# Turning row maxima by element-wise DMA through device memory, and dividing the last group of heads on all partitions

### What does this kernel compute?

```python
# layer 0
scores = einsum('bhqd,bhkd->bhqk', Q, K) / sqrt(16)
attn = softmax(scores, axis=-1)
x = layernorm(x + (attn @ V) @ W_o.T + b_o)
# layer 1: layer norm first, weights rounded to -1, 0, 1 times their mean magnitude
q = layernorm(x) @ bit_quant(Wq).T + bq
probs = softmax(einsum('bqhd,bkhd->bhqk', q, k) / 4, axis=-1)
x = x + (probs @ v) @ bit_quant(Wo).T + bo
```

### What was edited?

For groups 1 to 15 (TURNED_BY_DMA) the two transposes, their bank of PSUM and the copy are gone. SyncE's queue issues two DMAs that write nm_parts element by element, transposed, into a tensor in device memory, waits until both have landed, and issues a third that reads the turned rows into q_stack. VectorE, before it overwrites a buffer of maxima, waits for those writes instead of the copy.

At the end, the last group's 64 rows x 256 queries are laid out as 128 partitions x 128 queries, and one reciprocal and one product divide them. The last output projection is split for it: the group before it (64 rows of attn) and the last group each have a product of their own, the latter with a copy of half of the output weights placed by a DMA into other partitions.

```diff
+    maxima = dram("maxima", (2, 2 * GH, HQ), kind="Internal")
...
         def place_max(eng, G):
             g, half = G % NG, unit_of(G) % 2
+            if G in TURNED_BY_DMA:
+                eng.wait_ge(max_split, G + 1)
+                if G >= 2:
+                    eng.wait_ge(max_placed[G % 2], (G // 2) * 16)
+                for qb in range(QB):
+                    eng.dma_start(maxima[G % 2, :, P * qb:P * qb + P].rearrange("n p -> p n"),
+                                  nm_parts[:, G % 2, qb].rearrange("p i k j -> p (i k j)").bitcast(F32),
+                                  allow_slow_non_contiguous=True).then_inc(max_kept, 16)
+                eng.wait_ge(max_kept, 16 * QB * (TURNED_BY_DMA.index(G) + 1))
+                eng.dma_start(q_stack[MAX_ROWS, 2 * g:2 * g + 2, HQ * half:HQ * half + HQ].bitcast(F32),
+                              maxima[G % 2]).then_inc(max_placed[G % 2], 16)
+                return
...
+            def last_heads(dst, first):
+                for qb in range(QB):
+                    mm = nc.tensor.matmul(dst[last_rows[qb], :], eye[:, first:P:2],
+                                          o_raw[:, (GROUPS - 1) % 2, P * qb:P * qb + P], start=True, stop=True)
+                return mm
+
+            def last_part(bank, qb):
+                pe.wait_ge(attn_ready[UNITS - 1, NC - 1], qb + 1)
+                nc.tensor.matmul(bank[:, 0:D], attn[0:P // 2, NC - 1, P * qb:P * qb + P], wo[0:P // 2, NL - 1, NC - 1, :],
+                                 start=False, stop=False).then_inc(parts_made, 1)
...
-            nc.tensor.matmul(last_values, eye[:, 0:P:2], o_raw[:, (GROUPS - 1) % 2, :], start=True, stop=True
-                             ).then_inc(last_moved, 1)
-            for bank, item in zip(banks, outs):
-                project_out(bank, item, NC - 1).then_inc(ring_full, 1)
+            last_heads(last_values, 0).then_inc(last_moved, 1)
...
+            for qb in range(QB):
+                last_part(banks[qb], qb)
...
+            for qb, bank in enumerate(banks):
+                right = wo[last_rows[0], NL - 1, NC - 1, :] if qb == 0 else wo_low
+                nc.tensor.matmul(bank[:, 0:D], last_attn[last_rows[qb], :], right, start=False, stop=True
+                                 ).then_inc(ring_full, 1)
...
             def divide_last():
-                rows, c = slice(P - GH * DH, P), NC - 1
                 dve.wait_ge(ring_full, NUMBER["dens",] + 1)
-                for qb in range(QB):
-                    qs = slice(P * qb, P * qb + P)
-                    nc.vector.reciprocal(dens[rows, c, qs], bank_of(("dens",))[rows, qs]).then_inc(last_inverted, 1)
-                    dve.wait_ge(last_moved, 1)
-                    dve.wait_ge(last_inverted, qb + 1)
-                    nc.vector.tensor_tensor(attn[rows, c, qs], last_values[:, qs], dens[rows, c, qs], ALU.mult
-                                            ).then_inc(attn_ready[UNITS - 1, c], 1)
+                dve.wait_ge(max_cleared[NL], 16)
+                nc.vector.reciprocal(last_inverse, bank_of(("dens",))[:, 0:P]).then_inc(last_inverted, 1)
+                dve.wait_ge(last_moved, 1)
+                dve.wait_ge(last_inverted, 1)
+                nc.vector.tensor_tensor(last_attn, last_values, last_inverse, ALU.mult
+                                        ).then_inc(attn_ready[UNITS - 1, NC - 1], 1)
```

More of the change, by code:

```diff
@@ L107 @@
 OUT_STEP = 14
+PARTS_AHEAD = 1
 AFTER_TILES = {('xnT', 0), ('o', 1, 1), ('k', 1, 0, 1), ('o', 2, 1), ('k', 1, 1, 0), ('xnT', 1), ('o', 2, 0), ('o', 0, 1), ('q1', 1), ('bo', 0)}
@@ L138 @@
 BY_VECTOR_KINDS = ("max", "gam", "bo", "dens", "sq0")
+TURNED_BY_DMA = tuple(range(1, GROUPS))
 TO_VECTOR = {('v', 1, 1), ('v', 1, 3)}
@@ L178, in plan_items @@
     for G in range(1, GROUPS):
-        side[KB * G - MAXT_LEAD[G - 1]].append(("maxT", G))
+        if G not in TURNED_BY_DMA:
+            side[KB * G - MAXT_LEAD[G - 1]].append(("maxT", G))
     for n, item in enumerate([("k", 1, c, kh) for c in range(NC) for kh in range(KH)]):
@@ L309, in build_program @@
         ln0 = bcast_rows[:, NL:2 * NL, :]
-        last_values = ps[P - GH * DH:P, 0, 0, 0:HQ]
+        last_values = ps[:, 0, 0, 0:P]
+        last_inverse, last_attn = (zeros[:, P * n:P * n + P] for n in range(2))
+        last_rows = [slice(P // QB * (QB - 1 - qb), P // QB * (QB - qb)) for qb in range(QB)]
+        wo_low = rows[0:P // 2, 0, :]
         raw_ctx = probs[:, 0:KH, :].rearrange("p k (c n) -> p k c n", c=NC)
@@ L360, in build_program @@
         max_split = sem("max_split")
+        max_kept = sem("max_kept")
         max_placed = [sem(f"max_placed{n}") for n in range(2)]
@@ L372, in build_program @@
         last_moved = sem("last_moved")
+        wo_copied = sem("wo_copied")
+        parts_made = sem("parts_made")
         last_inverted = sem("last_inverted")
@@ L594, in _ @@
                 if s == KB * NG * 3 + OUT_STEP:
+                    sp.wait_ge(w_quantized, O + 1)
+                    wait_emptied(sp, ("xnT", 1))
+                    sp.dma_start(wo_low, wo[P // 2:P, NL - 1, NC - 1, :]).then_inc(wo_copied, 16)
                     sp.wait_ge(y_ready, QB * (UNITS - 1))
@@ L745, in fill @@
                     pe.wait_ge(o_copied, GROUPS)
-                    mm = nc.tensor.matmul(dst[P - GH * DH:P, 0:HQ], eye[:, 1:P:2], o_raw[:, (GROUPS - 1) % 2, :],
-                                          start=True, stop=True)
+                    mm = last_heads(dst[:, 0:P], 1)
                 elif kind == "o":
@@ L828, in _ @@
             banks = [start_item(item) for item in outs]
-            for bank, item in zip(banks, outs):
-                for c in range(NC - 1):
-                    project_out(bank, item, c)
-            for of in range(VALUES_AFTER[STEPS - 1].stop, STEPS):
+            for of in range(VALUES_AFTER[STEPS - 1].stop, STEPS - 1):
                 values(of)
+            for bank, item in list(zip(banks, outs))[:PARTS_AHEAD]:
+                project_out(bank, item, 0)
+            values(STEPS - 1)
             fill(("dens",))
-            nc.tensor.matmul(last_values, eye[:, 0:P:2], o_raw[:, (GROUPS - 1) % 2, :], start=True, stop=True
-                             ).then_inc(last_moved, 1)
-            for bank, item in zip(banks, outs):
-                project_out(bank, item, NC - 1).then_inc(ring_full, 1)
+            last_heads(last_values, 0).then_inc(last_moved, 1)
+            for bank, item in list(zip(banks, outs))[PARTS_AHEAD:]:
+                project_out(bank, item, 0)
+            for qb in range(QB):
+                last_part(banks[qb], qb)
+            pe.wait_ge(wo_copied, 16)
+            pe.wait_ge(parts_made, QB)
+            pe.wait_ge(attn_ready[UNITS - 1, NC - 1], QB + 1)
+            for qb, bank in enumerate(banks):
+                right = wo[last_rows[0], NL - 1, NC - 1, :] if qb == 0 else wo_low
+                nc.tensor.matmul(bank[:, 0:D], last_attn[last_rows[qb], :], right, start=False, stop=True
+                                 ).then_inc(ring_full, 1)
         @block.scalar
@@ L1018, in join_max @@
                         dve.wait_ge(max_split, G - 1)
-                        wait_emptied(dve, ("maxT", G - 2))
+                        if G - 2 in TURNED_BY_DMA:
+                            dve.wait_ge(max_kept, 16 * QB * (TURNED_BY_DMA.index(G - 2) + 1))
+                        else:
+                            wait_emptied(dve, ("maxT", G - 2))
                     halves = negmax[:, G % 2].rearrange("p k n -> p n k")
```

### What does the profiler show before the change?

One profiled execution on the slowest core, in us unless ns is written; L12 is line 12 of the kernel. 1 busy time (PEld: TensorE's weight loads), 2 busy tenths in 40 slices (PEclk: granted clock), 3 DMA queues, 4 the chain that ended last, 5 costly groups with the idle time before them and its releaser, 6 DMA issues.

```text
span 262.7 us, 6804 instructions; the slowest of 8 cores (259.4 to 262.7 us)
## 1 busy us (share of the span) xinstructions
PE 236.3 (90%) x2080; PEld 143.2 (55%) x2080; DVE 204.4 (78%) x388; ACT 166.6 (63%) x213; POOL 80.5 (31%) x83
## 2 busy tenths in 40 slices
PE   5899997899999999969879899979999989999883
PEld 5665574565655555545665555645646455655441
DVE  4677778578779899896869899899779989885034
ACT  2543338576777676476638667568767677378960
POOL 8280595585239970141200100052231000000100
PEclk9999999999999999997999999999999999999999
DMA  6683079100665800000012000000021000010101
GB/s 188 189 249 86 1 173 269 43 13 12 193 132 112 178 20 4 12 4 5 28 46 82 22 4 21 2 12 9 31 79 56 5 13 21 2 52 14 38 7 40
DMA packets 11113, 16.21 MB, mean 62 GB/s; under 512 B 4280, under 2 KB 7608, under 8 KB 11080
## 3 DMA queue, kind: packets, MB, share of 16 engines
q1 hardware_dynamic: 10012, 13.09, 19.0%
q0 software_dynamic: 624, 1.64, 2.0%
q10 hardware_dynamic: 444, 1.06, 1.2%
HBM read 4.79 MB, written 0.52 MB: 20 GB/s over the span
## 4 chain that ended last, share of the span: by engine, by line
PE 65%; DVE 9%; issue 9%; DMA 9%; ACT 5%; POOL 1%; ACTq 0%; DVEq 0%; POOLq 0%; SPq 0%
PE ring L674 21%; PE po L804 20%; PE ps L781 10%; DVE negmax L1045 6%; PE ps L626 4%; DMA q_stack<-q_split_next 3%; DMA late<-w_qkv 3%; PE ring L646 3%; PE ring L634 3%; ACT probs L976 2%; DMA q_stack<-q_split 1%; PE ps L706 1%; PE ring L651 1%; PE ring L682 1%; DVE dens L1126 1%
## 5 line engine op out<-in xcount | busy, mean ns | idle before, releaser
L1045 DVE TENSOR_REDUCE negmax<-ring 128x1 f32<-128x512 f32 x256 | 162.3, 684 | 22.9 <-PE ring L674 21.6
L976 ACT ACTIVATE probs<-ps 128x1024 f32<-128x1024 f32 x128 | 128.1, 1023 | 47.3 <-PE ps L781 46.6
L674 PE MATMUL ring<-k_stack,q_stack 64*128 64x512 f32 x256 | 94.5, 464 | 10.7 <-DVE negmax L1045 4.6
L781 PE MATMUL ps<-q_stack,k_stack 64*128 64x256 f32 x512 | 81.2, 305 | 2.5 <-ACT probs L976 1.8
L674 PEld LDWEIGHTS ring<-k_stack,q_stack 64*128 64x128 f32 x256 | 41.8, 184 | 56.3 <-issue 54.4
L781 PEld LDWEIGHTS ps<-q_stack,k_stack 64*128 64x128 f32 x512 | 56.7, 185 | 9.8 <-issue 8.4
L804 PE MATMUL po<-probs,vx 128*32 128x256 f32 x768 | 55.4, 391 | 0.9 <-ACT o_raw L942 0.8
L804 PEld LDWEIGHTS po<-probs,vx 128*32 128x32 f32 x768 | 18.8, 109 | 17.1 <-issue 6.0
L1325 POOL TENSOR_TENSOR attn<-attn,dens 128x256 f32<-128x256 f32 x5 | 3.7, 734 | 65.0 <-DMA dens<-dinv 65.0
L804 PE MATMUL po<-probs,k_split 128*32 128x256 f32 x256 | 18.6, 388 | 0.0
L1259 POOL TENSOR_TENSOR rstd<-var,mhalf 128x2 f32<-128x2 f32 x4 | 2.9, 714 | 42.8 <-DVE var L1005 42.8
(11 more groups left out here) (123 smaller groups left out, 216.0 us busy)
## 6 DMA issues: line engine op xcount, KB each, us to landing
k_stack<-k_split SPq DMA_DIRECT2D x12, 256.0 KB, 4.1
k_stack<-k_split_next SPq DMA_DIRECT2D x9, 256.0 KB, 4.7
q_stack<-q_split SPq DMA_DIRECT2D x9, 128.0 KB, 2.7
attn<-o_raw SPq DMA_DIRECT2D x15, 64.0 KB, 2.0
q_stack<-q_split_next POOLq DMA_DIRECT2D x3, 256.0 KB, 6.9
q_stack<-q_split POOLq DMA_DIRECT2D x6, 128.0 KB, 2.3
dens<-dinv SPq DMA_DIRECT2D x20, 32.0 KB
probs<-ctxT SPq DMA_DIRECT2D x1, 512.0 KB, 5.1
```

The source lines that it names most:

```text
L674: mm = nc.tensor.matmul(dst, q_stack[lane, 2 * g + j, at:at + P], k_stack[l][lane, 2 * g + j, BANK * kh:BANK * kh + BANK], start=True, sto ...
L781: mm = nc.tensor.matmul(ps[:, s % 2, i, HQ * j:HQ * j + HQ], k_stack[l][lane, 2 * g + j, P * kb:P * kb + P], q_stack[lane, 2 * g + j, HQ * ...
L976: nc.scalar.activation(probs[:, s % PROBS, :], ps[:, s % 2].rearrange("p i n -> p (i n)"), ACT.Exp, scale=SCALE).then_inc(probs_ready, 1)
L1045: nc.vector.tensor_reduce(negmax[:, G % 2, kh, col:col + 1], src, AX.X, ALU.max, negate=True).then_inc(vector_emptied, 1)
```

### How fast was the old version?

| what | before |
|---|---|
| time, median of 3 runs | 265.34 us (265.01 to 267.54) |
| the profiled execution's own time | 264.43 us |
| its span on the slowest core | 262.7 us |
| TensorE busy | 236.3 us (90%) |
| VectorE busy | 204.4 us (78%) |
| ScalarE busy | 166.6 us (63%) |
| GpSimd busy | 80.5 us (31%) |
| chain that ended last | TensorE 65%, VectorE 9%, DMA 9%, issue 9%, ScalarE 5% |

### What was predicted before the run?

TensorE, 90% busy, was taken as the bound, stalled by late maxima: an 8.5 us way, 2.5 us late over some 14 groups, costs 35 us, less 9 us gained: 26 us. Predicted 288 us, range 258 to 318 us.

### Faster or slower?

The kernel now needs 88.2% more time.

The changed kernel takes 498.08 us (494.66 to 501.96, 4 runs) against 265.17 us; the ratio is 1.882, with a 95% interval of 1.874 to 1.890. The profiled execution's span is 492.8 us on its slowest core, 230.1 us more than before.

The account below looks back on a forecast made before the run.

Parts of the forecast that it names:

- The order of events: Next group's first scores on TensorE: they cannot start before that group's maxima lie in q_stack, so a late maximum stalls it.
- The slack: Tenth group, from the split's end at 175.96 us to the next group's scores at 181.91 us: 6.0 us for the way.
- The new division of the last group: Kernel's end: one reciprocal of 0.96 us and one product leave a serial chain, saving about 1.2 us.
- the price of the elements: Element writes: 128 pieces per engine at 20 ns, 2.6 us a group, perhaps twice that; from 256-byte pieces, only a bound.
- the last DMA: Third transfer of each group's new way, issued after the writes land: issue and landing take another 2.0 us.
- The gain: 30 of 32 transposes off TensorE: about 8 us; with all maxima in time, about 257 us; faster by over 1%: 0.20.
- The sum itself: Whole kernel: 2.5 us late over some 14 groups is 35 us, less 9 us gained: 26 us; predicted 288 us.

### Why the prediction had the right direction and a far too small size

The forecast was a slowdown to 288 us; 498.08 us was measured, against 265.17 us before.

**The main cause.** The element writes into device memory take 10.9 to 21.5 us to land on the slowest core, because 2,048 pieces of 4 bytes go side by side into 8 KB. They lie on the path of every group: in the chain that ended last they are 200.4 of 492.8 us, 13.4 us for each of 15 groups. Two runs that differ only in the addresses show it. With the writes kept, and zeros from SBUF placed in q_stack instead of the rows read back, the kernel took 494.5 us. With those same writes 64 bytes apart they landed in 4.1 us (median) and the kernel took 302.7 us. Sent to SBUF, each partition's pieces into a partition of their own, they landed in 2.3 us and the kernel took 281.5 us.

**What held.** The order of events was right: maxima later than the next group's first scores stall TensorE, which has nothing else to do. The slack, the time from the maxima to the scores that need them, was right on average: 6.0 us forecast from one group, 5.8 us over the 15 groups of the changed kernel. The new division of the last group was forecast to save 1.2 us; with it alone the kernel took 264.1 us against 265.4 us.

**What one group's slack hid.** The 15 groups have from 3.4 to 11.2 us. With the elements sent to SBUF the whole way took some 4.9 us, less than 6.0 us, and still the rows were late in ten groups, by 14.6 us together.

**The step that failed: the price of the elements.** On top of the 2.0 us of a small transfer it was taken as 128 pieces per DMA engine at 20 to 40 ns, 2.6 to 5.2 us a group, from a stretch of 256-byte pieces between two places in SBUF. The writes landed in 13.4 us on average, so this term was 11.4 us. For pieces into SBUF the bound held with room to spare: they landed in 2.3 us, where 2.0 us and the term make 4.6 to 7.2 us. It says nothing of device memory, since there the engines are not what is busy: their share was 0.11 while the writes were under way. No row of the kernel before had a small write into device memory, so no bound could be had from it, and the range should have been open on the slow side. The Trainium skill's page "DMA: Bandwidth & Descriptors" states in its section "Specifications" that below 512 bytes the engines read, modify and write. The trace agrees that writes below 512 bytes can be slow, but of 4-byte writes in equal number the packed ones landed in 10.9 to 21.5 us and the spaced ones in 4.1 us (median), so the size alone does not give the time.

**A second step: the last DMA was taken at 2.0 us.** This DMA places the turned rows in q_stack. In the changed kernel it took 1.9 to 8.9 us on the slowest core, 17% of the chain or 5.5 us a group.

**A step that was missing: the clock.** In a long wait TensorE's granted clock falls to 0.50 of full speed, 1.2 GHz, and the first products after it run slower: the first four after one wait took 0.92 us, four of the same kind before it 0.56 us. Its busy time grew from 236.3 to 264.0 us although some 6 us of transposes had gone. The three largest groups of products, the same in number, took 29.6 us more, at a mean clock of 0.754 instead of 0.992.

**The gain did not come either.** 8 us were forecast from the transposes, and 257 us as the time if every maximum arrived in time. With the same detour in 32-byte pieces, whose writes landed in 1.5 us, the kernel took 268.45 us; with the transposes back on TensorE, and the new division of the last group in both, it took 264.11 us. So even a fast detour costs 4.3 us more than the transposes. On the slowest cores TensorE waited 4.7 us for the rows, against 0.5 us with the transposes. Its products took 310 instead of 308 ns and 473 instead of 466 ns, at a mean clock of 0.962 instead of 0.993, and its busy time was 237.5 us against 236.5 us although the transposes had gone. What they had taken was lost again in waits and slower products.

**The sum itself.** By its own terms, 26 us on top of 265.3 us, the forecast is 291 us; the 288 us given are 3 us below that. Against a miss of 210 us this matters little.

**What a fixed price per piece would say.** After the result I took the number of pieces to be the cost, (10.9 - 2.0) us / 2,048 = 4.4 ns a piece. That fell: with half of the pieces, packed into half of the memory, the kernel still took 487.1 us, and the same number of pieces into SBUF landed in 2.3 us. That pieces beside each other wait for one another fits all runs, but it is a reading and not shown. How large a stretch of memory such pieces share, and whether spacing helps by separating them or by using more parts of the memory, was not tried.

### What carries over to other kernels?

A transfer's price cannot be taken from the engines' busy time when it goes to another memory: look for a row with the same destination and the same piece size, and without one leave the range open. Scattering 4-byte pieces side by side into device memory took some ten microseconds or more here with 2,048 and with 1,024 of them, while 32-byte pieces landed in 1.5 us. An operation taken off a busy engine gains nothing if what replaces it is longer than the slack in front of its reader: compare the whole way, issue to landing, with the slack of every group and not of one, and add the lower clock of the engine that waits.

### What did the runs show of the hardware that was not expected?

**Half as many packed writes took as long.** With 1,024 packed pieces per group they took 11.4 to 20.4 us on the slowest core, with 2,048 10.9 to 21.5 us.

**Writes of one core seem to hold up transfers of another.** Where a core's writes are short, its next DMA is often long. Two chains of the changed kernel over the same group show it, core 2 and then core 3, each counted from its own start:

```profile
169.08 17.62 DMA maxima<-nm_parts
186.77 2.01 DMA q_stack<-maxima
```

```profile
165.66 12.14 DMA maxima<-nm_parts
177.86 8.62 DMA q_stack<-maxima
```

Core 3's DMA of 8 KB, which places the turned rows, ran while core 2's writes were under way. So it is in the chains of all eight cores, paired as 0 and 1, 2 and 3, 4 and 5, 6 and 7: if the cores started together, all 54 of these DMAs that took over 4 us ran for over 1 us beside writes of the other core of the pair, and 63 of the 66 shorter ones did not. With the cores paired otherwise only 33 to 37 of the 54 did. The writes themselves took 17.5 us (median of 54) when the other core's had begun earlier and were still under way, and 10.9 us (median of 11) when they had the pair to themselves. It is no matter of reading device memory: with the rows placed from SBUF, core 2 had the same beside 13.75 us of writes on core 3 from 258.78 us:

```profile
251.10 11.48 DMA maxima<-nm_parts
262.70 8.66 DMA q_stack<-nm_t
```

The Trainium skill's page "HBM Reference" states in its section "Specifications (TRN2)" that the two cores of a domain share its bandwidth. The traces agree that two cores share something, as the 54 of 54 above, but the last case, from SBUF to SBUF, shows that the delay reaches a transfer whose data touch no device memory. That cores hold each other up was read from their times side by side, and no run isolated it.

**Spacing costs memory and saves time.** 2,048 pieces, each in 64 bytes of its own, landed in 4.1 us (median) where the packed ones needed 10.9 us or more on the slowest core.
